# The state's product in 32x32 tiles, and the out product split around the scores

## The chip, the cores and the metric

One NeuronCore of one Trainium2 chip runs the kernel. The metric is the device time of one execution in microseconds (us). The engines are TensorE (PE in the rows, its weight loads PEld), VectorE (DVE), ScalarE (ACT), GpSimd (POOL) and SyncE (SP), which issues the DMAs.

## What is computed

A layer norm of x feeds two branches, whose results are added to x: a retention layer (8 heads of 32, a decaying causal product of q, k and v, a group norm per head, a gate, an out product) and a feed-forward layer whose inputs and weights are first rounded to blocks of FP4. x is 8 sequences of 1024 rows of 256, all in fp32.

```python
xn = _layernorm(x)
# retention
Q = _xpos(jnp.einsum('bse,hed->bhsd', xn, W_Q))
K = _xpos(jnp.einsum('bse,hed->bhsd', xn, W_K), downscale=True)
V = jnp.einsum('bse,hed->bhsd', xn, W_V)
scores = jnp.einsum('bhsd,bhtd->bhst', Q, K) * D[None]      # D: gamma**(s-t) where s >= t
Y = jnp.einsum('bhst,bhtv->bhsv', scores, V)
Yn = ((Y - mu) / jnp.sqrt(var + EPS)).reshape(b, s, h * dv) * gn_weight + gn_bias
attn = silu(xn @ W_G) * Yn @ W_O
# feed-forward, fp4(.) rounds blocks of 16 to a grid
h = silu(fp4(xn) @ fp4(w_gate).T) * (fp4(xn) @ fp4(w_up).T)
out = x + attn + fp4(h) @ fp4(w_down).T
```

## The kernel before, in words

The 8192 rows are cut into 64 tiles of 128 rows; eight tiles in a row are the chunks of one sequence. One step `i` of the program works on several tiles at once: the products into q, k, v, the gate, and gate/up for tile i, the inner products of the retention and the quantising of h for tile i-1, the down and out products for tile i-2, the last addition for tile i-3, and the layer norm of tiles ahead. Each engine has its own hand-written order of these pieces (`step(i)` in each engine's block), and semaphores hold them together. Nothing is scheduled by a tool: what stands earlier in an engine's `step` is issued earlier.

The retention goes chunk by chunk. Decay and position are folded into tables, so a chunk's output is (masked scores) x v plus (state) x q, where the state is the running sum of k x v over the chunks before. For the first chunk of a sequence the sum is empty, so 56 of the 64 tiles have a state's product; the last chunk's sum is not needed, so 56 add to it. Heads are in two groups g of four heads r. In one group the state is four blocks of 32x32. The kernel before sums them compactly (`state_sum`, VectorE, line 670), and ScalarE spreads them over the diagonal of a 128x128 matrix per group (`state`, lines 791 to 798), the rest of which is cleared once by GpSimd. TensorE then multiplies with one full 128x128 matmul per group (line 926). The matmul of the masked scores with v (line 961) adds into the same PSUM area; its output has 32 columns of the array per head. The scores themselves (line 1080) use 32 rows of the array per head.

The PSUM banks are shared by time: banks 2 to 5 (`quad[:, 0:4]`) hold the gate/up and v/gate products, then the scores, then in banks 4 and 5 the retention's output (`b_yT`) and in banks 2 and 3 the turned h. VectorE masks the scores in two halves, `masked1` (line 705, banks 4 and 5) at the end of step i-1 and `masked0` (line 581, banks 2 and 3) early in step i; TensorE may write h's transposes into banks 2 and 3 only after `masked0`.

TensorE's order from the v/gate product to the masked scores' product, in the kernel before: v/gate product (lines 899 to 901, into `quad`), the rest of the down product (1053 to 1064), the first two thirds of the out product (1069, 1070), the scores (1080), the last third of the out product (1087); then, next step: the q/k product (899 to 901, into `bank`), the state's product (926), the transposes of x (934), z (944) and h (949, 953), the masked scores x v (961), k x v (971), the down product (984, 985).

Four chains from other engines meet this order:

- z: ScalarE's silu of the gate (782) and copy of v (783) start when the v/gate product is done; its xT_hi (789) follows; GpSimd then makes xT_lo (471), x_shift (475), gate_gn (487) and z (432) in this order, and TensorE's transposes of z (944) wait for z.
- VectorE, from the scores: masked1 (705), the block maximum of x (570), the output's addition y_out (576, waits for `out_ready`, the end of the out product), masked0 (581), h_inv (583), qk_sin (589), xqT_lo (592), qk_cos (595).
- k x v (971) of TensorE waits for xqT_lo, whose bank it writes; GpSimd's rope addition (448) waits for qk_cos and for k x v.
- SP stores y_out when `summed` (line 576's semaphore) says so; TensorE's down product of the next tile (984) waits for `summed` too, as it writes the same bank.

Of the kernel before, what the change touches and what calls it, by code (L numbers as in the profile page):

```python
# [16 lines left out]
P = 128  # L17
B, S, D = 8, 1024, 256
H, HD = 8, 32
G = 2  # L20
# [22 lines left out]

def tables():

    pos = np.arange(S, dtype=np.float64)[:, None]
    pair = np.arange(HD) // 2
    scale = ((2 * pair + 0.4 * HD) / (1.4 * HD))[None, :]
    ang = pos * (1.0 / 10000.0 ** (pair / (HD // 2)))[None, :]
    log_gam = np.log(1.0 - np.exp(np.linspace(math.log(1.0 / 32), math.log(1.0 / 128), H)))  # L50
    cos, sin = [], []
    sign = np.where(np.arange(HD) % 2 == 0, -1.0, 1.0)[None, :]
    for way in (1, -1):
        for h in range(H):
            size = scale ** (way * pos / SCALE_BASE) * np.exp(way * pos * log_gam[h])
            cos.append((np.cos(ang) * size)[:, ::2])
            sin.append(np.sin(ang) * size * sign)
    by_chunk = lambda t: np.concatenate(t, 1).reshape(CHUNKS, P, -1).transpose(1, 0, 2)
    causal = np.tile((np.arange(P)[None, :] >= np.arange(P)[:, None])[:, None, :], (1, G, 1))

    by_head = np.eye(P) - np.kron(np.eye(HG), np.full((HD, HD), 1.0 / HD))
    return dict(cos=by_chunk(cos), sin=by_chunk(sin), causal=causal.reshape(P, G * P), ident=np.eye(P), by_head=by_head)


def block_kernel(nc, x, xT, w_qkvg_d, w_o, gn_d, w_gu_d, w_down_d, cos_d, sin_d, causal_d, ident_d, by_head_d, out):
# [3 lines left out]
    with ExitStack() as ctx:  # L69
# [71 lines left out]
        state_sum = sb("state_sum", [P, G * HD])  # L141
        state = sb("state", [P, D])
# [81 lines left out]
        summed = sem("summed")  # L224
        masked0 = sem("masked0")
        h_inverted = sem("h_inverted")
        rope_sin = sem("rope_sin")
# [56 lines left out]
        state_copy = sem("state_copy")  # L284
# [4 lines left out]
        st_ready = sem("st_ready")  # L289
# [3 lines left out]
        h1_turned = sem("h1_turned")  # L293
        yT_ready = sem("yT_ready")
# [10 lines left out]
        down_l0 = sem("down_l0")  # L305
        out_high = sem("out_high")
        s_ready = sem("s_ready")
        out_ready = sem("out_ready")
# [21 lines left out]
        def heads(ap):  # L330
            return ap.rearrange("p (h d) -> p h d", d=HD)

# [195 lines left out]
        def _(dve):  # L528
# [37 lines left out]
            def step(i):  # L566
# [4 lines left out]
                if exists(i - 3):  # L571
                    t = i - 3
                    dve.wait_ge(out_ready, t + 1)
                    if t >= 2:
                        dve.wait_ge(stored, 16 * (t - 1))
                    dve.tensor_tensor(y_out[:, t % 2, :], b_out, x_in[:, t % SLOTS, :], ALU.add).then_inc(summed, 1)
                if exists(i - 1):
                    t = i - 1
                    if t == 0:
                        dve.wait_ge(mask_landed, 16)  # L580
                    dve.tensor_tensor(probs[:, 0:2, :], quad[:, 0:2, 0:G * P], mask, ALU.mult).then_inc(masked0, 1)
                    dve.wait_ge(h_recip, t + 1)
                    dve.tensor_scalar(h_inv[:], h_rec[:], SIX, 1e12, ALU.mult, ALU.min).then_inc(h_inverted, 1)  # L583
                if exists(i):
# [30 lines left out]
                if exists(i + 2):  # L615
                    t = i + 2
                    if t == 0:
                        dve.wait_ge(cleared, 3)
# [46 lines left out]
                if exists(i - 1) and kept(i - 1):  # L665
                    t = i - 1
                    if t % CHUNKS == 0:
                        dve.tensor_copy(state_sum[:], b_kv[:, 0:G * HD]).then_inc(kv_add, 1)
                    else:
                        dve.tensor_tensor(state_sum[:], state_sum[:], b_kv[:, 0:G * HD], ALU.add).then_inc(kv_add, 1)  # L670
# [43 lines left out]
        def _(act):  # L714
            def step(i):
# [74 lines left out]
                if exists(i - 1) and kept(i - 1):  # L790
                    t = i - 1
                    if t == 0:
                        act.wait_ge(cleared, 3)
# [82 lines left out]
            def load_functions():  # L876

                act.wait_ge(cleared, 3)
# [18 lines left out]
        def _(pe):  # L897
# [5 lines left out]
            def step(i):  # L903
# [17 lines left out]
                if exists(i - 1) and later(i - 1):  # L921
                    t = i - 1
# [17 lines left out]
                if exists(i - 2):  # L940
# [13 lines left out]
                    ins.then_inc(h1_turned, 1)  # L954
                if exists(i - 1):
                    t = i - 1
                    pe.wait_ge(masked0, t + 1)
                    for g in range(G):
                        for r in range(HG):
                            rows, head = slice(r * HD, (r + 1) * HD), (g * HG + r) * HD  # L960
                            ins = pe.matmul(b_yT[g][rows, :], val[:, head:head + HD], probs[:, r, g * P:(g + 1) * P],  # L961
                                            start=t % CHUNKS == 0, stop=True)
                    ins.then_inc(yT_ready, 1)
                if exists(i - 1) and kept(i - 1):
# [3 lines left out]
                    for g in range(G):  # L968
                        for r in range(HG):
                            rows, head = slice(r * HD, (r + 1) * HD), (g * HG + r) * HD  # L970
                            ins = pe.matmul(b_kv[rows, g * HD:(g + 1) * HD], qk[:, D + head:D + head + HD], val[:, head:head + HD],  # L971
# [77 lines left out]
                if exists(i - 2):  # L1049
# [16 lines left out]
                    if t == 0:  # L1066
                        pe.wait_ge(wo_low, 1)
                    for k in range(KD):
                        pe.matmul(b_out, zT_hi[:, k], w_out_hi[:, k], start=False, stop=False)
                        ins = pe.matmul(b_out, zT_hi[:, k], w_out_lo[:, k], start=False, stop=False)  # L1070
                    ins.then_inc(out_high, 1)
# [12 lines left out]
                if exists(i - 2):  # L1084
                    t = i - 2
                    for k in range(KD):
                        ins = pe.matmul(b_out, zT_lo[:, k], w_out_hi[:, k], start=False, stop=k == KD - 1)  # L1087
                    ins.then_inc(out_ready, 1)
# [101 lines left out]
def layouts(x, w_q, w_k, w_v, w_g, w_o, gn_w, gn_b, w_gate, w_up, w_down):  # L1190

    rows = lambda w: w.reshape(-1, P, w.shape[-1]).transpose(1, 0, 2)
    heads = lambda w: w.transpose(0, 2, 1).reshape(D, D)
    w_gu = [w[c * GW:min((c + 1) * GW, F)] for c in (2, 1, 0) for w in (w_gate, w_up)]
# [27 lines left out]
```

## Time and profile before

| what | value |
|---|---|
| median of 3 runs | 902.4 us (901.42 to 902.75) |
| the profiled execution | 902.86 us |
| its span, first to last instruction | 901.1 us |
| PE busy | 868.1 us, 96% |
| DVE busy | 834.8 us, 93% |
| POOL busy | 679.6 us, 75% |
| ACT busy | 495.2 us, 55% |
| mean granted TensorE clock | 0.991 |

A timeline row has the start in us, the duration in us, the engine, the line, the operation with output and inputs, and how many instructions were merged; in brackets the idle time in front and what ended it. An fp32 matmul appears as two records (x16 for eight matmuls), a transpose or an fp32r matmul as one. Matmuls overlap, and the duration of one includes its way through the array: what one costs is read from start to start, not from its duration.

### The profile page before, as it was taken

What the parts mean: (1) busy time and instruction counts of PE and PEld (TensorE: products, weight loads), DVE (VectorE), ACT (ScalarE), POOL (GpSimd) and SP (SyncE); (2) the same over time, 40 slices, a digit from 0 to 9 for tenths busy, and PEclk for the clock granted to TensorE, in tenths of its full rate; (3) what the DMA queues carried; (4) which work ended last, traced back from release to release, by engine and by line L of the source; (5) the groups of instructions that cost most, each with busy time, mean ns of one, the idle gap of its engine ahead of it and who ended that gap; (6) DMA issues with size and microseconds to landing.
All of it is one profiled execution on the core that took longest, in us unless ns stands there. A gap on an engine that the chain in (4) does not pass through costs nothing.

```text
span 901.1 us, 20383 instructions
## 1 busy us (share of the span) xinstructions
PE 868.1 (96%) x7698; PEld 763.9 (85%) x7698; DVE 834.8 (93%) x1883; ACT 495.2 (55%) x1370; POOL 679.6 (75%) x795
## 2 busy tenths in 40 slices
PE   2889999999999999999999999999999999999996
PEld 1768888888888888888888888888888888888885
DVE  7879999999999999999999999999999999999984
ACT  5655555555555555555555555555555555555542
POOL 4767787777778777777877877787787777778774
PEclk9899999999999999999999999999999999999999
DMA  9200110110111011011101101100110110110000
GB/s 339 73 1 19 36 37 19 36 37 22 32 36 36 19 37 36 20 35 36 33 23 36 36 19 37 36 31 25 36 37 19 36 37 24 31 37 12 8 13 18
DMA packets 30049, 33.62 MB, mean 37 GB/s; under 512 B 3328, under 2 KB 28672, under 8 KB 29696
## 3 DMA queue, kind: packets, MB, share of 16 engines
q1 hardware_dynamic: 29808, 32.26, 11.4%
q8 instruction: 61, 1.00, 0.5%
q14 instruction: 36, 0.29, 0.1%
q10 hardware_dynamic: 144, 0.07, 0.0%
HBM read 23.92 MB, written 8.39 MB: 36 GB/s over the span
## 4 chain that ended last, share of the span: by engine, by line
PE 93%; POOL 3%; DVE 2%; ACT 1%; issue 1%; DMA 0%; POOLq 0%; DVEq 0%
PE quad L899 12%; PE quad L901 12%; PE quad L900 12%; PE quad L1080 5%; PE quad L961 4%; PE quad L984 4%; PE bank L901 3%; PE bank L900 3%; PE bank L899 3%; PE bank L1017 3%; PE quad L1087 3%; PE quad L926 3%; PE quad L1064 3%; PE quad L985 2%; PE quad L949 2%; PE quad L953 2%
## 5 line engine op out<-in xcount | busy, mean ns | idle before, releaser
L899 PE MATMUL quad<-w_gu_hi,xqT_hi 128*128 128x512 f32 (+1 forms) x384 | 150.3, 391 | 0.9 <-DVE xqT_lo L592 0.9
L901 PE MATMUL quad<-w_gu_hi,xqT_lo 128*128 128x512 f32 (+1 forms) x384 | 144.4, 376 | 0.0
L900 PE MATMUL quad<-w_gu_lo,xqT_hi 128*128 128x512 f32 (+1 forms) x384 | 143.3, 373 | 0.0
L463 POOL TENSOR_TENSOR rstd<-var_eps,power 128x9 f32<-128x9 f32 x67 | 124.1, 1853 | 5.6
L452 POOL TENSOR_TENSOR x_quot<-xn,x_inv 128x256 f32<-128x256 f32 x64 | 40.4, 632 | 90.9 <-DVE x_inv L640 90.9
L471 POOL TENSOR_TENSOR xT_lo<-xT_in,xT_hi 128x256 fp32r<-128x256 f32 x64 | 47.4, 740 | 61.7 <-ACT xT_hi L789 61.7
L438 POOL TENSOR_TENSOR h_quot<-h,h_inv 128x704 f32<-128x704 f32 x64 | 88.8, 1388 | 6.3 <-DVE h_inv L583 1.3
L721 ACT ACTIVATE xqT_hi<-bank 128x256 fp32r<-128x256 f32 x64 | 24.6, 384 | 121.1 <-PE bank L934 121.1
L448 POOL TENSOR_TENSOR qk<-qk_cos,qk_sin 128x512 f32<-128x512 f32 x64 | 82.8, 1293 | 7.6 <-PE bank L971 0.9
L487 POOL TENSOR_TENSOR gate_gn<-gate,gn 128x512 f32<-128x512 f32 x64 | 83.3, 1301 | 0.2 <-ACT gate L782 0.2
L901 PEld LDWEIGHTS quad<-w_gu_hi,xqT_lo 128*128 128x128 f32 x384 | 72.5, 189 | 11.5
L899 PEld LDWEIGHTS quad<-w_gu_hi,xqT_hi 128*128 128x128 f32 x384 | 72.7, 189 | 8.9 <-issue 1.1
L900 PEld LDWEIGHTS quad<-w_gu_lo,xqT_hi 128*128 128x128 f32 x384 | 72.9, 190 | 8.6
L650 DVE SCALAR_TENSOR_TENSOR h_grid<-h_magic,h_diff 128x704 f16<-128x704 bf16 x64 | 76.5, 1196 | 0.0
L770 ACT ACTIVATE silu<-quad 128x512 f32<-128x512 f32 x64 | 38.3, 598 | 53.1 <-PE quad L901 53.1
L461 POOL TENSOR_SCALAR var_eps<-moments 128x9 f32<-128x9 f32 x67 | 60.3, 900 | 7.4 <-DVE moments L648 4.4
L705 DVE TENSOR_TENSOR probs<-quad,causal 128x512 f32<-128x512 f32 x64 | 44.2, 690 | 23.1 <-PE quad L1080 23.1
L744 ACT ACTIVATE y_sq<-bank 128x256 f32<-128x256 f32 x64 | 24.6, 384 | 74.5 <-PE bank L1011 74.4
L753 ACT ACTIVATE x_magic<-x_quot 128x256 bf16<-128x256 f32 x64 | 26.7, 417 | 70.3 <-POOL x_quot L452 70.3
L660 DVE TENSOR_TENSOR hq<-h_grid,h_scale 128x704 f32<-128x704 f16 x64 | 57.8, 902 | 0.1
L797 ACT ACTIVATE state<-state_sum 32x64 f32<-32x64 f32 x224 | 56.1, 250 | 1.9
L636 DVE SCALAR_TENSOR_TENSOR h_diff<-h_magic,h_quot 128x704 f32<-128x704 bf16 x64 | 57.1, 892 | 0.1
(178 smaller groups left out, 2953.6 us busy)
## 6 DMA issues: line engine op xcount, KB each, us to landing
x_in<-in_x_dram SPq DMA_DIRECT2D x64, 128.0 KB, 2.1
xT_in<-in_xT_dram SPq DMA_DIRECT2D x64, 128.0 KB, 2.2
out_dram<-y_out SPq DMA_DIRECT2D x64, 128.0 KB, 1.7
sin<-const_sin_dram SPq DMA_DIRECT2D x1, 1792.0 KB, 10.9
raw<-in_w_gu_dram SPq DMA_DIRECT2D x2, 512.0 KB, 6.5
w_qkvg<-in_w_qkvg_dram SPq DMA_DIRECT2D x1, 1024.0 KB, 7.3
cos<-const_cos_dram SPq DMA_DIRECT2D x1, 896.0 KB, 7.0
raw<-in_w_down_dram SPq DMA_DIRECT2D x2, 352.0 KB, 7.7
```

Of the source, the lines that this page charges most:

```text
L438: pool.tensor_tensor(blocks(h_quot[:]), blocks(h[:]), spread(h_inv[:]), ALU.mult).then_inc(h_divided, 1)
L448: pool.tensor_tensor(qk[:], qk_cos[:], qk_sin[:], ALU.add).then_inc(rope_add, 1)
L461: pool.tensor_scalar(var_eps[:], moments[:, 1:], EPS, None, ALU.add).then_inc(var_ready, 1)
L463: pool.tensor_tensor(rstd[:, (t + 3) % RING, 0:1 + H], var_eps[:], power[:], ALU.pow).then_inc(rstd_ready, 1)
L487: pool.tensor_tensor(gate_gn[:, t % 2, :, :], gate[:].unsqueeze(1).broadcast_to([P, 2, D]), gn[:], ALU.mult).then_inc(gate_scaled, 1)
L636: dve.scalar_tensor_tensor(h_diff[:], h_magic[:], LEAST, h_quot[:], ALU.max, ALU.subtract).then_inc(h_diffed, 1)
L650: dve.scalar_tensor_tensor(h_grid[:], h_magic[:], LEAST, h_diff[:], ALU.max, ALU.subtract).then_inc(h_gridded, 1)
L660: dve.tensor_tensor(blocks(hq[:, 0:F]), blocks(h_grid[:]), spread(h_scale[:]), ALU.mult).then_inc(h_quant, 1)
L797: ins = act.activation(tiles(state[:])[rows, :, rows], heads(state_sum[:])[rows], ACT.Copy)
L899: pe.matmul(out, hi[:, k], w_hi[:, k], start=start, stop=False)
L900: pe.matmul(out, hi[:, k], w_lo[:, k], start=False, stop=False)
L901: return pe.matmul(out, lo[:, k], w_hi[:, k], start=False, stop=stop)
```

## The change

The state keeps its compact form (`state` is now 64 columns wide and is what VectorE sums), ScalarE's spreading and GpSimd's clearing go away. Its product becomes eight matmuls, each on 32 rows and 32 columns of the array. So that the eight take eight different places, the heads of the second group are turned by one place within q and k (`ORDER` in the tables and the weights, `place` in the kernel): head r of group g reads rows of place (r + g) mod 4 and writes columns of place r. The product moves from behind the q/k product to between the transposes of h and the masked scores' product, and has no wait of its own.

On TensorE the scores now come before the first two thirds of the out product, and the last third moves behind the next step's q/k product, in front of the transposes of x and z. On VectorE the output's addition moves behind masked0 and h_inv.

```diff
+ORDER = [*range(HG), *(HG + (r - 1) % HG for r in range(HG))]
-        for h in range(H):
+        for h in ORDER:
...
-        state_sum = sb("state_sum", [P, G * HD])
-        state = sb("state", [P, D])
+        state = sb("state", [P, G * HD])
...
+        def quarter(r):
+            return slice(r * HD, (r + 1) * HD)
+        def place(g, r):
+            return quarter((r + g) % HG)
...
-            pool.memset(state[:], 0.0).then_inc(cleared, 1)
-            pool.wait_ge(cleared, 3)
+            pool.wait_ge(cleared, 2)
...
                     dve.tensor_reduce(x_max[:], blocks(xn[:, t % 2, :]), ...)
-                if exists(i - 3):
-                    t = i - 3
-                    dve.wait_ge(out_ready, t + 1)
...
                     dve.tensor_tensor(probs[:, 0:2, :], quad[:, 0:2, 0:G * P], mask, ALU.mult).then_inc(masked0, 1)
                     dve.wait_ge(h_recip, t + 1)
                     dve.tensor_scalar(h_inv[:], h_rec[:], SIX, 1e12, ALU.mult, ALU.min).then_inc(h_inverted, 1)
+                if exists(i - 3):
+                    t = i - 3
+                    dve.wait_ge(out_ready, t + 1)
...
-                if exists(i - 1) and kept(i - 1):          (ScalarE)
-                    act.wait_ge(kv_add, kept_upto(t))
-                    for r in range(HG):
-                        rows = slice(r * HD, (r + 1) * HD)
-                        ins = act.activation(tiles(state[:])[rows, :, rows], heads(state_sum[:])[rows], ACT.Copy)
-                    ins.then_inc(state_copy, 1)
...
(TensorE, behind the q/k product)
-                if exists(i - 1) and later(i - 1):
-                    pe.wait_ge(state_copy, kept_upto(t - 1))
-                    pe.wait_ge(masked1, t + 1)
-                    for g in range(G):
-                        ins = pe.matmul(b_yT[g], state[:, g * P:(g + 1) * P], qT[:, g, :], start=True, stop=False)
-                    ins.then_inc(st_ready, 1)
+                if exists(i - 3):
+                    t = i - 3
+                    for k in range(KD):
+                        ins = pe.matmul(b_out, zT_lo[:, k], w_out_hi[:, k], start=False, stop=k == KD - 1)
+                    ins.then_inc(out_ready, 1)
...
(TensorE, behind the transposes of h)
+                if exists(i - 1) and later(i - 1):
+                    for g in range(G):
+                        for r in range(HG):
+                            rows = place(g, r)
+                            ins = pe.matmul(b_yT[g][quarter(r), :], state[rows, g * HD:(g + 1) * HD], qT[rows, g, :], start=True, stop=False)
+                    ins.then_inc(st_ready, 1)
...
(TensorE, end of the step: the scores now stand in front of these)
                     for k in range(KD):
                         pe.matmul(b_out, zT_hi[:, k], w_out_hi[:, k], start=False, stop=False)
                         ins = pe.matmul(b_out, zT_hi[:, k], w_out_lo[:, k], start=False, stop=False)
                     ins.then_inc(out_high, 1)
-                if exists(i - 2):
-                    for k in range(KD):
-                        ins = pe.matmul(b_out, zT_lo[:, k], w_out_hi[:, k], start=False, stop=k == KD - 1)
-                    ins.then_inc(out_ready, 1)
```

## Rows read from the trace of the kernel before

**Rows 1.** The page, busy time, share of span and instructions of each engine.
```profile
PE 868.1 (96%) x7698; PEld 763.9 (85%) x7698; DVE 834.8 (93%) x1883; ACT 495.2 (55%) x1370; POOL 679.6 (75%) x795
```

**Rows 2.** Timeline of PE, a step with a state's product.
```profile
457.17 0.39 PE L901 MATMUL quad<-w_qkvg_hi,xT_lo 128*128 128x512 f32 x1
...
458.94 0.28 PE L1069 MATMUL quad<-w_out_hi,zT_hi 128*128 128x256 f32 x1
459.06 0.28 PE L1070 MATMUL quad<-w_out_lo,zT_hi 128*128 128x256 f32 x1
459.27 0.73 PE L1080 MATMUL quad<-qT,kT 32*128 32x128 f32 x16
...
461.66 0.61 PE L926 MATMUL quad<-qT,state 128*128 128x128 f32 x4
462.11 0.38 PE L934 MATMUL bank<-ident,xq 128*128 128x128 f32 x2
462.32 0.38 PE L944 MATMUL bank<-ident,z 128*128 128x128 f32 x2
462.54 0.49 PE L949 MATMUL quad<-ident,hq 128*128 128x128 f32 x3
...
463.29 0.64 PE L961 MATMUL quad<-probs,val 128*32 128x128 f32 x16
463.86 0.39 PE L984 MATMUL quad<-w_dn_hi,hT_hi 128*128 128x256 f32 x1
```

**Rows 3.** Timeline of PE, the next step, whose tile is a sequence's first chunk (line 926 absent).
```profile
470.29 0.39 PE L901 MATMUL quad<-w_qkvg_hi,xT_lo 128*128 128x512 f32 x1
...
474.78 0.38 PE L934 MATMUL bank<-ident,xq 128*128 128x128 f32 x2
475.05 0.44 PE L944 MATMUL bank<-ident,z 128*128 128x128 f32 x2
475.32 0.49 PE L949 MATMUL quad<-ident,hq 128*128 128x128 f32 x3
```

**Rows 4.** Timeline of POOL, z in these two steps.
```profile
461.13 0.74 POOL L432 TENSOR_TENSOR z<-y_part,gate_gn 128x256 f32<-128x256 f32 x1
...
474.26 0.74 POOL L432 TENSOR_TENSOR z<-y_part,gate_gn 128x256 f32<-128x256 f32 x1
```

**Rows 5.** Line 432's instructions: duration ns min/median/max.
```profile
L432 POOL TENSOR_TENSOR z<-y_part,gate_gn x64: 720/739/755, 65.8 to 892.2; 128x256 f32<-128x256 f32 x64
```

**Rows 6.** Timeline of PE in windows of under 0.1 us: masked scores' product beginning.
```profile
449.85 0.27 PE L953 MATMUL quad<-ident,hq 128*128 128x128 f32 x1
450.06 0.30 PE L961 MATMUL quad<-probs,val 128*32 128x128 f32 x1
...
450.06 0.32 PE L961 MATMUL quad<-probs,val 128*32 128x128 f32 x4
...
450.06 0.43 PE L961 MATMUL quad<-probs,val 128*32 128x128 f32 x8
...
450.06 0.54 PE L961 MATMUL quad<-probs,val 128*32 128x128 f32 x12
```

**Rows 7.** Timeline of ACT, the step of group 2.
```profile
457.96 0.47 ACT L783 ACTIVATE val<-quad,rstd 128x256 f32<-128x256 f32 x1
...
458.63 1.04 ACT L797 ACTIVATE state<-state_sum 32x64 f32<-32x64 f32 x4
```

**Rows 8.** Timeline of DVE, the step of group 2.
```profile
460.07 0.69 DVE L705 TENSOR_TENSOR probs<-quad,causal 128x512 f32<-128x512 f32 x1 [0.38 <-PE quad L1080]
...
461.00 0.41 DVE L576 TENSOR_TENSOR y_out<-quad,x_in 128x256 f32<-128x256 f32 x1
461.33 0.68 DVE L581 TENSOR_TENSOR probs<-quad,causal 128x512 f32<-128x512 f32 x1
...
462.02 0.74 DVE L589 SCALAR_TENSOR_TENSOR qk_sin<-bank,rstd,sin 128x512 f32<-128x512 f32 x1
462.94 0.42 DVE L592 TENSOR_TENSOR xqT_lo<-bank,xqT_hi 128x256 fp32r<-128x256 f32 x1 [0.18 <-ACT xqT_hi L721]
```

**Rows 9.** Timeline of PE and POOL, the last tile's step.
```profile
882.60 0.68 PE L926 MATMUL quad<-qT,state 128*128 128x128 f32 x4 [0.47 <-DVE probs L705]
...
883.56 1.39 POOL L438 TENSOR_TENSOR h_quot<-h,h_inv 128x704 f32<-128x704 f32 x1 [1.28 <-DVE h_inv L583]
```

More of the change, by code:

```diff
@@ L293, in block_kernel @@
         h1_turned = sem("h1_turned")
+        st_ready = sem("st_ready")
         yT_ready = sem("yT_ready")
@@ L583, in step @@
                     dve.tensor_scalar(h_inv[:], h_rec[:], SIX, 1e12, ALU.mult, ALU.min).then_inc(h_inverted, 1)
+                if exists(i - 3):
+                    t = i - 3
+                    dve.wait_ge(out_ready, t + 1)
+                    if t >= 2:
+                        dve.wait_ge(stored, 16 * (t - 1))
+                    dve.tensor_tensor(y_out[:, t % 2, :], b_out, x_in[:, t % SLOTS, :], ALU.add).then_inc(summed, 1)
                 if exists(i):
@@ L617, in step @@
                     if t == 0:
-                        dve.wait_ge(cleared, 3)
+                        dve.wait_ge(cleared, 2)
                     dve.wait_ge(x_stats, t + 1)
@@ L667, in step @@
                     if t % CHUNKS == 0:
-                        dve.tensor_copy(state_sum[:], b_kv[:, 0:G * HD]).then_inc(kv_add, 1)
+                        dve.tensor_copy(state[:], b_kv[:, 0:G * HD]).then_inc(kv_add, 1)
                     else:
-                        dve.tensor_tensor(state_sum[:], state_sum[:], b_kv[:, 0:G * HD], ALU.add).then_inc(kv_add, 1)
+                        dve.tensor_tensor(state[:], state[:], b_kv[:, 0:G * HD], ALU.add).then_inc(kv_add, 1)
                 if exists(i):
@@ L876, in load_functions @@
             def load_functions():
-                act.wait_ge(cleared, 3)
+                act.wait_ge(cleared, 2)
                 act.activation(scratch[:], power[:], ACT.Silu)
@@ L959, in step @@
                         for r in range(HG):
-                            rows, head = slice(r * HD, (r + 1) * HD), (g * HG + r) * HD
-                            ins = pe.matmul(b_yT[g][rows, :], val[:, head:head + HD], probs[:, r, g * P:(g + 1) * P],
+                            head = (g * HG + r) * HD
+                            ins = pe.matmul(b_yT[g][quarter(r), :], val[:, head:head + HD], probs[:, (r + g) % HG, g * P:(g + 1) * P],
                                             start=t % CHUNKS == 0, stop=True)
@@ L969, in step @@
                         for r in range(HG):
-                            rows, head = slice(r * HD, (r + 1) * HD), (g * HG + r) * HD
-                            ins = pe.matmul(b_kv[rows, g * HD:(g + 1) * HD], qk[:, D + head:D + head + HD], val[:, head:head + HD],
+                            key, head = D + g * P + place(g, r).start, (g * HG + r) * HD
+                            ins = pe.matmul(b_kv[place(g, r), g * HD:(g + 1) * HD], qk[:, key:key + HD], val[:, head:head + HD],
                                             start=True, stop=True)
@@ L1065, in step @@
                     ins.then_inc(down_l0, 1)
-                    if t == 0:
-                        pe.wait_ge(wo_low, 1)
-                    for k in range(KD):
-                        pe.matmul(b_out, zT_hi[:, k], w_out_hi[:, k], start=False, stop=False)
-                        ins = pe.matmul(b_out, zT_hi[:, k], w_out_lo[:, k], start=False, stop=False)
-                    ins.then_inc(out_high, 1)
                 if exists(i):
@@ L1085, in step @@
                     t = i - 2
+                    if t == 0:
+                        pe.wait_ge(wo_low, 1)
                     for k in range(KD):
-                        ins = pe.matmul(b_out, zT_lo[:, k], w_out_hi[:, k], start=False, stop=k == KD - 1)
-                    ins.then_inc(out_ready, 1)
+                        pe.matmul(b_out, zT_hi[:, k], w_out_hi[:, k], start=False, stop=False)
+                        ins = pe.matmul(b_out, zT_hi[:, k], w_out_lo[:, k], start=False, stop=False)
+                    ins.then_inc(out_high, 1)
             def sources(m):
@@ L1193, in layouts @@
     heads = lambda w: w.transpose(0, 2, 1).reshape(D, D)
+    w_q, w_k = w_q[ORDER], w_k[ORDER]
     w_gu = [w[c * GW:min((c + 1) * GW, F)] for c in (2, 1, 0) for w in (w_gate, w_up)]
```

17 lines of the change are left out of this document (4 added, 13 removed).

## The prediction

> **What bounds the kernel now.** I read the page first: PE is busy 96% of the span, DVE 93%, POOL 75%, ACT 55% [rows 1]. Two engines close to full means that the totals decide nothing, so I went to the timeline of PE. In a step in the middle its instructions follow each other without a bracket, that is without idle time, and one step with a state's product takes 13.23 us: in every such step the same line starts 13.23 us later. PE sets the end there, and a change is worth what it does to PE's chain of starts. DVE has two gaps in such a step, 0.38 us in front of masked1 and 0.18 us in front of xqT_lo [rows 8], 0.56 us in all, so DVE has some 12.67 us of work and takes the bound if a step gets shorter than that.
>
> The next thing to read is which wait of PE would end late if something in front of it went away. The trace has this experiment in it: the first chunk of each sequence has no state's product, so that step shows PE with the 0.45 us already gone from the place that the change clears. There were seven such steps in the middle of the run and they all look like the one shown. In a step with the product, x's transposes start at 462.11, z's at 462.32, h's at 462.54: 0.43 us from x to h [rows 2]. POOL finished z at 461.13 + 0.74 = 461.87 [rows 4], 0.45 us before it is used. In the step without, z ends at 474.26 + 0.74 = 475.00, and PE had x's transposes at 474.78, z's at 475.05, h's at 475.32: 0.54 us [rows 3, 4]. So PE waits for z there, and it costs 0.54 - 0.43 = 0.11 us. z's chain is fixed to the v/gate product and not to PE's other work: from the last matmul of that product to the end of z it is 461.87 - 457.17 = 4.70 us in one step and 475.00 - 470.29 = 4.71 us in the other [rows 2 to 4].
>
> **The change part by part.** Steps are measured from the last v/gate matmul, 457.17 [rows 2].
>
> *The full-array state product leaves.* It starts at 461.66 and x's transposes at 462.11 [rows 2]: -0.45 us on PE's path.
>
> *The order of out product and scores.* Before: four out matmuls, scores, two out matmuls, q/k product. After: scores, four out matmuls, q/k product, two out matmuls. Between the v/gate product and x's transposes the same instructions run, with the same two changes of array tiling around the scores; only the state's product is missing. So the sum there is 0, and x's and z's transposes stand where rows 3 have them: z's wait of 0.11 us comes into each of the 56 steps. z's shortest execution took 0.02 us less than the median [rows 5], and DVE will stand still beside z (below), which may leave POOL freer; I take 0.10 us. That the scores come earlier by four out matmuls, 4 x 0.12 = 0.48 us (458.94 to 459.06 is one [rows 2]), needs v_copy: ACT's val ends at 457.96 + 0.47 = 458.43 [rows 7], the scores would start at 459.27 - 0.48 = 458.79 [rows 2]. That is 0.36 us of cover; if it were gone, PE would wait for what is missing.
>
> *The eight small products.* No row shows a matmul on 32 rows and 32 columns. The nearest is the masked scores' product (eight fp32 matmuls, 16 records, on four column places of the array). The narrow windows show how it runs [rows 6]: four records are begun at 450.06, the end of what is in flight moves from 0.32 to 0.43 to 0.54 us as four more come each time. As many records run abreast as there are different places, each rank of records takes 0.11 us, and being one of four costs 0.02 us more than being alone (0.30 and 0.32). The new product has eight places, so I take two ranks of eight: 0.43 us for two ranks, 0.03 for four more beside each other. In front of the masked scores' product PE changes its tiling: the last transpose starts at 449.85 and the product at 450.06, 0.21 us, where transposes follow each other at 0.11 us (three from 462.54 to h's second three take 0.33); this one is there before and after. The new one is a second change, between the small products and the masked scores' product. Such a change lets the new tiling begin 0.07 us before the modelled end of the last record (449.85 + 0.27 = 450.12 against 450.06 [rows 6]; 463.29 + 0.64 = 463.93 against 463.86 [rows 2]). So the product adds 0.43 + 0.03 - 0.07 = 0.39 us. Without a drain of the array between the two it is 2 x 0.11 = 0.22 us; with only four abreast, as in rows 6, and a drain it is what the masked scores' product takes, 463.86 - 463.29 = 0.57 us [rows 2]. The range is 0.22 to 0.57, and I take 0.39, as the three changes of tiling in rows 2 and 6 all show the drain (the third, into the scores, is 459.06 to 459.27, 0.21 us where an out matmul takes 0.12), and in rows 6 the number abreast is that of the places. The Trainium skill, TensorEngine Tiling (Array Packing), section Key Properties, says that changing the tiling mode, not just the tile, drains TensorE; the rows agree for the modes that they show (0.21 against 0.11 us), and no row has the pair needed here. By that rule the sum is the one taken.
>
> *ACT and POOL.* ACT loses four copies, 1.04 us a step [rows 7]; it has idle time and nothing that PE waits for stands behind them, since z's chain took the same 4.70 us in the step that lacks them. Worth 0. POOL loses one memset ahead of the first tile, 0.
>
> *The output's addition on VectorE.* It now waits for the last third of the out product, whose two matmuls end some 0.44 us before x's transposes' first result, about 4.7 us behind the v/gate product. DVE's masked1 to h_inv without y_out needs 462.02 - 460.07 - 0.33 = 1.62 us [rows 8] (0.33 is y_out's own, 461.00 to 461.33), and starts about 2.5 us behind, so DVE reaches y_out at 4.1 and stands for about 0.6 us; the two gaps of 0.38 and 0.18 us go in return. Queued behind it are qk_sin, xqT_lo and qk_cos: xqT_lo starts at about 5.7 (before: 462.94 - 457.17 = 5.77 [rows 2, 8]) so k x v and the rope addition, which wait for these two, see no difference. In a step without a state k x v may come up to 0.06 us late. masked0 ends earlier, so h's transposes keep their cover. SP's store starts 0.9 us later and no load waits for it, as the slots are eight deep.
>
> *The sum.* Per step -0.45 + 0.39 + 0.10 = +0.04 us. In the middle of the run 54 steps have it: +2.2 us. The first step with a state already waits for z, so the removal brings nothing there, and seven steps without one may lose 0.06: +0.3 together. At the end the state's product waited 0.47 us for masked1, and POOL's h_quot 1.28 us for h_inv [rows 9]; with the scores earlier and y_out out of the way masked0 and h_inv come 0.5 to 0.8 us earlier; what follows is held by h's transposes and the yT copy, so I count -0.5 us. Total +2.0 us on the profiled execution's 902.86 us (span 901.1 and 1.8 around it): 904.9. That execution lies 0.46 us above the median, 902.4, so by the median it is 904.4; I say 904.7.
>
> **The rivals.**
>
> *No drain between the two tilings* (the other side). The small products and the masked scores' product both use 32 columns, and if the array need not run empty between them the product is worth 0.22 instead of 0.39 us: 56 x 0.17 = 9.5 us less, 895.4 us. It decides from 0.35 us on: below that a step is shorter than before. For it: the column part of the tiling stays the same. Against it: every change of tiling in the rows has the drain.
>
> *Only four abreast.* If two of the eight that share rows of the array take turns, there are four ranks: 0.57 us, 56 x 0.18 = +10 us, 915 us. For it: the rows never show more than four. Against: rows 6 have four streams that each read all 128 rows at once, more than eight streams of 32 rows need.
>
> *The bank makes them take turns.* The four products of one group write one bank from four row places. If the array let only one row place write a bank at a time, two would run abreast (one for each bank): eight ranks, 0.39 + 6 x 0.11 = 1.05 us, +0.66 us a step, 56 of them 37 us: 942 us. No row shows four row places writing one bank: the scores give each place a bank of its own. The same page of the Trainium skill, section Gotcha 1: PSUM Pressure, says that different row tiles cannot access one PSUM bank at the same time, and leaves it to the software; here the four write different partitions of it. No run here shows it yet.
>
> *z's wait doesn't come*, because POOL's chain is faster by 0.1 us beside a DVE that stands still: 56 x 0.10 = 5.6 us less, 899.3 us. Against it: its shortest z was only 0.02 us faster [rows 5].
>
> **How the numbers follow.** Forecast 904.7 (903 to 906.5): 0.62. No drain 0.15; four abreast 0.12; bank 0.04; z free 0.05; something else 0.02. The range 895.0 to 908.0 reaches over the forecast, the missing drain and the free z, and leaves out four abreast and the bank, 0.16 to 0.18. 0.2% is 1.8 us, about what a measurement of this kernel can tell from no change. The forecast's own part lies around that line: 0.34 slower, 0.28 the same. With the others: faster 0.21, same 0.28, slower 0.51; no change and a small loss are hard to tell apart here.
>
> **What would show it.** In the trace after: 16 records of the small product in two ranks, about 0.39 us from their start to that of the masked scores' product; x's to h's transposes 0.54 us in every step; a bracket of about 0.6 us in front of y_out and none in front of masked1; steps of 13.27 us. A distance of 0.22 us says that there is no drain, 0.57 that four run abreast, about 1 us that the bank serves one. The forecast is wrong in sign if the distance is under 0.35 us, or if z's transposes don't wait.

## The result

| | before | after |
|---|---|---|
| median of 18 runs each | 902.37 us (901.26 to 904.34) | 903.77 us (902.75 to 905.53) |
| ratio, 95% interval | | 1.0019 [1.0013, 1.0026] |
| the profiled execution | 902.86 us | 905.53 us |
| its span | 901.1 us | 903.7 us |
| mean granted TensorE clock | 0.991 | 0.988 |

The change costs 1.4 us, 0.13 to 0.26%; the forecast was 904.7 with a range of 895 to 908. The profiled execution of after is the longest of its 18, so single steps of the two traces are compared below, and whole times only by the medians.

Busy time on the page of after, as in [rows 1]:

```profile
PE 870.4 (96%) x8370; PEld 748.6 (83%) x8370; DVE 844.5 (93%) x1883; ACT 450.5 (50%) x1146; POOL 679.2 (75%) x794
```

PE has 672 records more (56 steps with 16 records instead of 4) and is busy for only 2.3 us more. ACT loses the 224 copies. DVE shows 9.7 us more with the same instructions: one of them now contains a wait (below).

The timeline of PE in after, a step with a state's product, and at the end the same line one step on; before is [rows 2]:

```profile
458.81 0.39 PE L900 MATMUL quad<-w_qkvg_hi,xT_lo 128*128 128x512 f32 x1
...
460.44 0.73 PE L1079 MATMUL quad<-qT,kT 32*128 32x128 f32 x16
...
463.06 0.40 PE L923 MATMUL quad<-w_out_hi,zT_lo 128*128 128x256 f32 x2
463.30 0.38 PE L931 MATMUL bank<-ident,xq 128*128 128x128 f32 x2
463.57 0.44 PE L941 MATMUL bank<-ident,z 128*128 128x128 f32 x2
463.84 0.49 PE L946 MATMUL quad<-ident,hq 128*128 128x128 f32 x3
464.17 0.49 PE L950 MATMUL quad<-ident,hq 128*128 128x128 f32 x3
464.59 0.45 PE L958 MATMUL quad<-qT,state 32*32 32x128 f32 x16
464.97 0.64 PE L966 MATMUL quad<-probs,val 128*32 128x128 f32 x16
...
471.96 0.39 PE L900 MATMUL quad<-w_qkvg_hi,xT_lo 128*128 128x512 f32 x1
```

From x's transposes to h's are 463.84 - 463.30 = 0.54 us, as in [rows 3], and 0.53 to 0.55 us in every step in the middle of after; [rows 2] has 0.43. GpSimd's z of the same step:

```profile
462.77 0.74 POOL L440 TENSOR_TENSOR z<-y_part,gate_gn 128x256 f32<-128x256 f32 x1
```

z is done at 463.51, 0.45 us before its use in the kernel before, and here just when x's two transposes have been issued (463.30 + 0.22 = 463.52); z's transposes start at 463.57, and h's come 0.27 us behind them instead of 0.22. No bracket marks this: a wait of 0.1 us is seen only from start to start. The small product takes 464.97 - 464.59 = 0.38 us up to the start of the masked scores' product.

One step says little about hundredths, so I took the starts of PE's lines in the 35 steps in the middle that have a state's product and add to the state, in both traces, each counted from the last v/gate matmul:

| start, us behind the last v/gate matmul | before | after |
|---|---|---|
| scores | 2.108 | 1.628 |
| x's transposes | 4.940 | 4.488 |
| z's transposes | 5.158 | 4.754 |
| h's transposes, first three | 5.377 | 5.030 |
| state's product | 4.493 | 5.778 |
| masked scores x v | 6.125 | 6.155 |
| k x v | 6.586 | 6.616 |
| last v/gate matmul of the next step | 13.233 | 13.280 |

x's transposes come 0.452 us earlier; from x's to h's 0.542 instead of 0.437 us, +0.105; from h's to the masked scores' product 1.125 instead of 0.748, +0.377, which is the small product's own distance (6.155 - 5.778). That is +0.030 at the masked scores' product. Another 0.017 us comes behind k x v, for which no run gave a cause. Together +0.047 a step. Steps without a state's product went from 12.902 to 12.897 us. From the last v/gate matmul of the first step to that of the last step it is 837.48 instead of 834.89 us, +2.59; 0.39 of this is the second step alone, the first with a state's product (13.280 instead of 12.893 us).

VectorE in the same step of after; before is [rows 8]:

```profile
461.23 0.69 DVE L713 TENSOR_TENSOR probs<-quad,causal 128x512 f32<-128x512 f32 x1
462.22 0.42 DVE L578 TENSOR_REDUCE x_max<-xn 128x16 f32<-128x256 f32 x1 [0.30 <-ACT xn L807]
462.56 0.68 DVE L583 TENSOR_TENSOR probs<-quad,causal 128x512 f32<-128x512 f32 x1
463.16 0.40 DVE L585 TENSOR_SCALAR h_inv<-h_rec 128x44 f32<-128x44 f32 x1
463.50 0.42 DVE L591 TENSOR_TENSOR y_out<-quad,x_in 128x256 f32<-128x256 f32 x1
...
464.50 0.41 DVE L600 TENSOR_TENSOR xqT_lo<-bank,xqT_hi 128x256 fp32r<-128x256 f32 x1
```

The waits of after (engine, line, for whom: us in total, times, the longest):

```profile
DVE x_max L578 <- ACT xn L807: 17.8, 55, 1.4
DVE h L684 <- ACT silu L778: 14.4, 52, 4.0
POOL qk L456 <- PE bank L976: 8.2, 48, 0.8
```

masked1 has no idle time in front any more, and y_out has none either, where I had foreseen 0.6 us. The idle time is elsewhere: 17.8 / 55 = 0.32 us in front of x_max, 14.4 / 52 = 0.28 us in front of h. And h_inv's record is 0.40 us long, where it was 0.17 us with the same 44 columns: y_out starts at 463.50, just behind the end of the last third of the out product (463.06 + 0.40), and I read the extra 0.23 us as y_out's wait, laid to the instruction in front.

### The profile page after: what moved, and what is told of

Same layout as the page of the kernel before. It is cut to its first block, busy times and chain, and to the rows that moved or that the text cites. A ratio compares the mean times of both kernels' runs of the same rounds, so it can differ in the third digit from the quotient of the medians.

```text
span 903.7 us, 21445 instructions
## 1 busy us (share of the span) xinstructions
PE 870.4 (96%) x8370; PEld 748.6 (83%) x8370; DVE 844.5 (93%) x1883; ACT 450.5 (50%) x1146; POOL 679.2 (75%) x794
## 4 chain that ended last, share of the span: by engine, by line
PE 93%; POOL 3%; DVE 2%; ACT 1%; issue 1%; DMA 0%; POOLq 0%; DVEq 0%
PE quad L900 12%; PE quad L898 12%; PE quad L899 12%; PE quad L1079 5%; PE quad L966 4%; PE quad L989 4%; PE bank L900 3%; PE bank L899 3%; PE bank L898 3%; PE bank L1022 3%; PE quad L1088 3%; PE quad L990 3%; PE quad L1069 2%; PE quad L946 2%; PE quad L950 2%; PE bank L941 2%
## 5 line engine op out<-in xcount | busy, mean ns | idle before, releaser
L807 ACT ACTIVATE xn<-x_in,x_shift,rstd 128x256 f32<-128x256 f32 x64 | 38.5, 601 | 78.6 <-POOL x_shift L483 78.6
L684 DVE TENSOR_TENSOR h<-silu,quad 128x512 f32<-128x512 f32 x64 | 43.9, 686 | 15.0 <-ACT silu L778 14.4
```

## The experiments

The theory is that of the prediction, with the sizes of the trace of after: z's wait takes back 0.105 us a step, the product's two ranks and one drain 0.377 of the 0.452 us that were cleared. Its rivals are that VectorE's new waits or the order of the scores, not z, carry the loss; that the small product's time is not a matter of ranks and a drain; and that the tiles bring nothing, wherever they stand. Ratios are against before, with their 95% intervals; medians of before beside them were 902.5 to 902.7 us, and each kernel ran 2 to 12 times.

**1. z's transposes behind h's, in after.** z then has 0.65 us more.

```diff
 (TensorE)
-                    pe.wait_ge(z_ready, t + 1)
-                    ...  transposes of z, z_turned
                     ...  transposes of h
+                    pe.wait_ge(z_ready, t + 1)
+                    ...  transposes of z, z_turned
 ...
 (ScalarE: zT_hi behind hT_hi; VectorE: zT_lo behind hT_lo)
+                    dve.wait_ge(z_high, t + 1)
```

> The changed kernel, with the transposes of z behind those of h on TensorE (ScalarE's zT_hi and VectorE's zT_lo move behind h's parts in the same way). Theory: the changed kernel pays 0.109 us a step for z, which comes 0.05 us after TensorE is ready for it; 0.66 us of h's transposes in front of z cover that. Steps of 13.277 become 13.17 us, 62 steps: -6.8 us. In the last step h's transposes no longer queue behind the late z: about -1.3 us more. So about 895.7 us. Rival 1: the 0.11 us between x's and h's transposes is no wait for z but the price of whatever group of transposes comes there; then steps stay at 13.28 and only the end gains, 902.5. Rival 2: the wait goes and another one of the same size comes (h's first part waits for masked0, or k x v for xqT_lo): steps stay at 13.25 or more.

Measured: 898.95 us, 0.9951 [0.9939, 0.9964], and steps of 13.187 us where after has 13.280. Its timeline of PE:

```profile
460.55 0.38 PE L932 MATMUL bank<-ident,xq 128*128 128x128 f32 x2
460.77 0.49 PE L945 MATMUL quad<-ident,hq 128*128 128x128 f32 x3
461.10 0.49 PE L949 MATMUL quad<-ident,hq 128*128 128x128 f32 x3
461.42 0.38 PE L953 MATMUL bank<-ident,z 128*128 128x128 f32 x2
461.74 0.45 PE L961 MATMUL quad<-qT,state 32*32 32x128 f32 x16
462.11 0.65 PE L969 MATMUL quad<-probs,val 128*32 128x128 f32 x16
```

The wait is gone: each group of transposes follows the one in front at 0.11 us for each transpose, and a step gains 0.093 of the 0.105 us. The trace of after has a step that agrees: in its last but one z is not late (0.436 us from x's to h's transposes), and that step takes 13.187 us too. So z's wait is what after loses by. The time of 895.7 was not reached. From the first step to the last the trace is 5.1 us shorter than that of after, where 6.8 were expected: steps with a state's product gained 0.093 instead of 0.107 us, and steps without one got longer (12.924 instead of 12.897 us) where 12.79 was expected. There k x v starts 0.483 us behind the masked scores' product instead of 0.461, and y's transposes 1.121 us behind the gate/up product instead of 1.05. In each of these steps in the middle k x v starts 0.05 us behind the end of xqT_lo, which VectorE makes as early as in after, and y's transposes 0.15 us behind the end of zT_lo, which the edit moved back; the kernel of experiment 8 has the same two distances, and steps with a state's product have 0.41 and 0.43. I read both as waits: a new wait in the place of the one removed. The kernel beats both before and after.

**2. The same move in before.** In before z is there 0.45 us ahead of its use, so nothing should be gained in steps with a state's product.

> The kernel before with the same move of z's transposes. Theory: there z has 0.45 us in hand in the 54 steps with a state's product, so their 13.233 us stay; only the seven steps without one gain 0.11 (0.8 us) and the end about 1.3: 900.3 us. If z's place were worth something by itself (the rival), the gain would be that of the run on the changed kernel, 8 us.

Measured: 902.31 us, 0.9997 [0.9987, 1.0007]. Steps with a state's product stay at 13.233 us, as the theory has it. The gain in the other steps turned into a loss, 13.058 instead of 12.902 us. The timelines of PE and DVE in one of them, and the wait:

```profile
475.07 0.38 PE L935 MATMUL bank<-ident,xq 128*128 128x128 f32 x2
475.48 0.55 PE L948 MATMUL quad<-ident,hq 128*128 128x128 f32 x3
...
474.42 0.42 DVE L576 TENSOR_TENSOR y_out<-quad,x_in 128x256 f32<-128x256 f32 x1
474.75 0.68 DVE L581 TENSOR_TENSOR probs<-quad,causal 128x512 f32<-128x512 f32 x1
...
PEld quad L948 <- DVE probs L581: 2.2, 8, 0.3
```

masked0 ends at 475.43 and h's transposes start at 475.48: with y_out in front of masked0 the mask is next in line behind z, 0.19 us later than PE would come. So with y_out in front of masked0 the mask is late as soon as z is out of the way. No run has experiment 1 with y_out in its old place, so what y_out's new place is worth there was only argued; experiment 3 shows it for after.

**3. y_out back in front of masked0, in after.** This tells what the third part of the change, y_out's new place, does.

```diff
+                    dve.wait_ge(out_ready, t + 1)
+                    ...  y_out, summed
                     ...  masked0, h_inv
-                    dve.wait_ge(out_ready, t + 1)
-                    ...  y_out, summed
```

> The changed kernel with VectorE's addition of the output in front of masked0 again. Theory: the addition can't start before the last third of the out product is done, 4.7 us behind the v/gate product; masked0 behind it then ends at 5.7 instead of 4.4, and h's transposes, which stand at 5.03, wait for it: +0.8 us in 63 steps, about 954 us. This is the price of moving the last third alone. Rival: masked0 has enough in hand, or VectorE makes the time up, and the steps stay at 13.28: 904 us.

Measured: 952.32 us, 1.0547 [1.0521, 1.0572]; steps of 14.045 us. DVE, PE and the waits of this kernel:

```profile
470.17 0.42 DVE L584 TENSOR_TENSOR y_out<-quad,x_in 128x256 f32<-128x256 f32 x1 [0.86 <-PE quad L923]
470.51 0.68 DVE L589 TENSOR_TENSOR probs<-quad,causal 128x512 f32<-128x512 f32 x1
...
471.24 0.55 PE L946 MATMUL quad<-ident,hq 128*128 128x128 f32 x3 [0.58 <-DVE probs L589]
...
DVE y_out L584 <- PE quad L923: 55.4, 63, 2.1
PEld quad L946 <- DVE probs L589: 50.9, 62, 1.1
```

VectorE stands 0.86 us for the last third of the out product, masked0 is queued behind it, and PE stands 0.58 us for masked0: a PE that waits for VectorE that waits for PE. 62 such waits of its weight loads are 50.9 us, and against after the kernel loses 48.6. With the last third of the out product behind the q/k product, y_out has to stand behind masked0.

**4. The scores back behind the first two thirds of the out product**, once in after and once in the kernel of experiment 1.

```diff
 (TensorE, end of the step)
-                    ...  scores
                     ...  first two thirds of the out product, out_high
+                    ...  scores
```

> The changed kernel with the scores behind the first two thirds of the out product again (TensorE's end of the step as before; the rest of the change stays). Theory: between the v/gate product and x's transposes the same work runs in either order, and masked0 would be done 0.4 us before h's transposes need it: nothing moves, 903.8 us (903 to 904.5). Rival: with the state's product gone from in front of them, h's transposes need the earlier scores: masked0 comes late and each step is 0.1 to 0.4 us longer, 910 us or more.

> The version with z's transposes behind h's, and the scores behind the first two thirds of the out product again. Theory: here h's transposes come 0.32 us earlier, at 4.71 us behind the v/gate product with their weights asked for at 4.6, and masked0 would be done at 4.60: a step stays within 0.06 us of 13.187, 899 to 902.5 us. Rival: if the earlier scores carry the gain, h waits as it does in the kernel before with z moved, whose steps without a state's product lost 0.19 us there: 63 x 0.19, 911 us.

Measured: 904.97 us, 1.0025 [1.0015, 1.0034], and 898.46 us, 0.9947 [0.9929, 0.9965]; steps of 13.285 and 13.174 us (13.280 and 13.187 with the scores in front). The first is a little over what was expected, but both intervals overlap with those of the kernels that they are to be compared with. The scores' place is worth nothing that these runs can tell: a step is 0.005 us longer in one pair and 0.013 shorter in the other, and that VectorE gets the scores earlier brings nothing.

**5. Four places instead of eight.** Without the turn of the second group both groups use the four tiles on the diagonal.

```diff
-ORDER = [*range(HG), *(HG + (r - 1) % HG for r in range(HG))]
+ORDER = [*range(H)]
-            return quarter((r + g) % HG)
+            return quarter(r)
 ...  (the masked scores' product reads probs[:, r] to match)
```

> The changed kernel without the turn of the second group's heads: head r of both groups uses rows and columns of place r, so the eight small products have four places of the array instead of eight. Theory: as many records run abreast as there are different places, each rank takes 0.11 us; four ranks instead of two, and the distance from the small product to the masked scores' product goes from 0.378 to 0.57 us: +0.19 us in 56 steps, +10.8 us, 914.6 us. Rival: the array works through the records at its own rate whatever the places are: the distance stays 0.38 and the time 903.8.

Measured: 914.64 us, 1.0134 [1.012, 1.0147]; steps of 13.473 us. **6. Eight products that read all 128 rows** (their result sums four heads and is not the reference's): the same tiling as that of the masked scores' product.

```diff
-    ins = pe.matmul(b_yT[g][quarter(r), :], state[rows, g * HD:(g + 1) * HD], qT[rows, g, :], start=True, stop=False)
+    ins = pe.matmul(b_yT[g][quarter(r), :], state[:, g * HD:(g + 1) * HD], qT[:, g, :], start=True, stop=False)
```

> The changed kernel, whose small product reads all 128 rows instead of 32 (so each head's result sums over four heads; this part of the result is not the reference's): eight matmuls of 128 rows and 32 columns, the tiling of the masked scores' product behind it. Theory: no change of tiling between the two, so no drain, but four places only: 4 x 0.109 = 0.44 us instead of 0.378, +0.06 us in 56 steps, +3.3 us, 907.1 us. Rival, the drain is there between any two groups of matmuls: 0.57 us, +10.8, 914.6. Rival, the drain is small change and the rows read make the price: 0.38 or less.

Measured: 907.92 us, 1.0056 [1.0042, 1.0069]; steps of 13.325 us. The timelines of PE in these two kernels, four places first:

```profile
468.11 0.64 PE L958 MATMUL quad<-qT,state 32*32 32x128 f32 x16
468.68 0.65 PE L966 MATMUL quad<-probs,val 128*32 128x128 f32 x16
```

```profile
464.20 0.64 PE L958 MATMUL quad<-qT,state 128*32 128x128 f32 x16
464.66 0.62 PE L966 MATMUL quad<-probs,val 128*32 128x128 f32 x16
```

On the mean of the steps in the middle the distance to the masked scores' product is 0.569 us with four places, 0.461 with 128 rows, 0.377 in after. The first two have four ranks of four, and differ by the change of tiling behind them: 0.108 us is the drain. The starts of the single records show the rest. In both kernels the second rank starts 0.133 us behind the first and each further one 0.109 behind the one in front; from the last rank to the masked scores' product it is 0.218 us with four places and 0.109 with 128 rows. So a rank is 0.109 us and the drain as much again. In after it is 0.133 us to the second rank and 0.244 from there on: a rank, the drain, and 0.026 for the four more records that a rank of eight has. Windows of under 0.1 us, as in [rows 6], show the ranks, with four places:

```profile
468.11 0.42 PE L958 MATMUL quad<-qT,state 32*32 32x128 f32 x8
...
468.11 0.53 PE L958 MATMUL quad<-qT,state 32*32 32x128 f32 x12
```

And in after:

```profile
464.59 0.34 PE L958 MATMUL quad<-qT,state 32*32 32x128 f32 x8
...
464.59 0.45 PE L958 MATMUL quad<-qT,state 32*32 32x128 f32 x16
```

In after eight records run abreast and end 0.34 us behind the start, the other eight 0.11 us later; with four places it is four more in each 0.11 us.

**7. The small product alone, at the old place** behind the q/k product, with the rest of before but for the turned heads and ScalarE's spreading, which is gone.

```diff
 (TensorE, behind the q/k product)
-                    pe.wait_ge(state_copy, kept_upto(t - 1))
+                    pe.wait_ge(kv_add, kept_upto(t - 1))
                     pe.wait_ge(masked1, t + 1)
                     for g in range(G):
-                        ins = pe.matmul(b_yT[g], state[:, g * P:(g + 1) * P], qT[:, g, :], start=True, stop=False)
+                        for r in range(HG):
+                            rows = place(g, r)
+                            ins = pe.matmul(b_yT[g][quarter(r), :], state[rows, g * HD:(g + 1) * HD], qT[rows, g, :], start=True, stop=False)
```

> The kernel before with the small product alone: eight matmuls on 32x32 places, the turned heads, no spreading by ScalarE, but at the old place behind the q/k product, with its two waits, and out product, scores and y_out in the old order. Theory: at the old place the product costs two drains of its own, one behind the q/k product (its last matmul ends 0.40 us after its start, the small product begins 0.07 earlier, 0.10 us more than now) and one in front of x's transposes, plus 0.06 us for the first transposes' weights: from the q/k product to z's transposes 0.98 us where it is 0.90 now, +0.08 us in 56 steps, and z, which then has even more time, never waits: 907.0 us. Rival: the small tiles are cheaper by themselves (0.22 us for two ranks instead of 0.45), and only the new place spoils it: 0.2 us a step less, 891 us.

Measured: 907.64 us, 1.0056 [1.0039, 1.0073]; steps of 13.340 us, 0.107 more than before.

```profile
462.68 0.40 PE L900 MATMUL bank<-w_qkvg_hi,xT_lo 128*128 128x512 f32 x1
463.01 0.45 PE L928 MATMUL quad<-qT,state 32*32 32x128 f32 x16
463.38 0.44 PE L936 MATMUL bank<-ident,xq 128*128 128x128 f32 x2
463.66 0.38 PE L946 MATMUL bank<-ident,z 128*128 128x128 f32 x2
```

From the last q/k matmul to the product it is 0.33 us where such matmuls follow each other at 0.23: the drain again, 0.1 us. Another lies behind the product: to x's transposes it is 0.378 us, as much as to the masked scores' product in after, two ranks and a drain. And from x's transposes to z's it is 0.274 us instead of 0.218 on the mean, which the expectation had put down to the transposes' weights and no run takes apart. From the last q/k matmul to z's transposes that is 0.98 instead of 0.90 us; another 0.027 us come behind k x v and stay open. Between products on the full array the small tiles pay for two changes of tiling, and are slower than the two full matmuls.

**8. The full product at the new place**, in the kernel of experiment 1, with ScalarE's spreading and the heads not turned: the counterpart of 7, as it changes the tiles and leaves the place.

```diff
 (TensorE, behind the transposes, kernel of experiment 1)
+                    pe.wait_ge(state_copy, kept_upto(t - 1))
+                    pe.wait_ge(masked1, t + 1)
                     for g in range(G):
-                        for r in range(HG):
-                            ...  eight small matmuls
+                        ins = pe.matmul(b_yT[g], state[:, g * P:(g + 1) * P], qT[:, g, :], start=True, stop=False)
```

> The version with z's transposes behind those of h, and in it the state's product as in the kernel before: ScalarE spreads the state, two full 128x128 matmuls, heads not turned; it stands at the new place, in front of the masked scores' product. All else as in that version (898.95 us). Theory: the full product costs 0.447 us wherever it stands and brings no change of tiling; the small one costs 0.377 with its drain; so 0.07 us a step more, 56 steps, +3.9 us, 902.9 us: that difference is all that the small tiles bring by themselves. Rival: the small tiles carry the gain and without them most of it goes, 906 us or more; or, on the other side, ScalarE's spreading and the place are worth nothing and the small tiles neither: 899 us.

Measured: 901.57 us, 0.9991 [0.9982, 1.0001]; steps of 13.240 us, 0.053 more than with small tiles.

```profile
461.22 0.38 PE L954 MATMUL bank<-ident,z 128*128 128x128 f32 x2
461.44 0.61 PE L961 MATMUL quad<-qT,state 128*128 128x128 f32 x4
461.98 0.65 PE L969 MATMUL quad<-probs,val 128*32 128x128 f32 x16
```

From z's transposes to the masked scores' product it is 0.758 us instead of 0.689 on the mean. With full matmuls one change of tiling lies on this way, with the small product there are two: the price of the small tiles is one drain here, where it was two at the old place, and their two ranks are short enough to save 0.069 us with it. 0.016 us of that is given back around the gate/up product, which no run explains. In neither kernel does PE wait for ScalarE's spreading. The tiles are worth 2.6 us at this place (901.57 - 898.95) and cost 5 at the old one. After has them at the right place, and z's wait in front (0.105 us a step) takes more than they bring.

## Why the prediction was right, and where it was not

*The full product's removal* was put at -0.45 us and measured -0.452.

*z's wait* was put at +0.10 and measured +0.105; about half of it is that z's transposes start late, the other half that h's follow them at a greater distance. The step that carried it was the look at the tile that lacks the product already: [rows 3] is this change on PE's side. Experiment 1 took the wait away and got 0.093 us of it back; experiment 2 showed it isn't there in before. The rival that z's wait stays away is out.

*The small product* was put at 0.39 and measured 0.377 us, with two ranks and a drain as the working had it. The parts were each found alone: a rank 0.109 (I had 0.11), four more records beside each other 0.026 (I had 0.03), the drain 0.108 between 32x32 and 128x32 (experiments 5 and 6; I had 0.10 from the transposes, 0.21 against 0.11). The rival without a drain is out by experiment 6: without a change of tiling four ranks take 0.461 us, two less would be 0.24, and after's two take 0.377. The rival of four abreast is experiment 5 itself, 914.64 us where I gave it 915. The bank's taking turns is out: eight records run abreast that write two banks, four row places into each. The Trainium skill, TensorEngine Tiling (Array Packing), section Gotcha 1: PSUM Pressure, which forbids different row tiles one bank at the same time, did not show as time in this case, where the four write different partitions of it. The rule of its section Key Properties, that a change of the tiling mode drains the array, holds in the runs for the pair that no row had: 0.569 against 0.461 us.

*The order of scores and out product* was put at 0, and experiment 4 found nothing.

*The sum* was +0.04 us a step and +2.2 in the middle, with +0.3 for the first step with a state's product and the steps without one. Measured from the first step to the last were +2.59: 0.39 in the first step with a state's product, where, as foreseen, the removal brings nothing, and 2.20 in all others. Of the 0.047 us a step the three terms give 0.030; the 0.017 behind k x v are in no term, and that the sum came so close is in part luck. The -0.5 at the end came as -0.76: counted from the last step's last v/gate matmul (878.86 in before, 881.64 in after) the last z's transposes start at 14.15 us in before and 13.39 in after. The bracket in front of the last state's product is gone, and 0.29 us stand in front of h's transposes, for masked0. Before:

```profile
893.01 0.69 PE L944 MATMUL bank<-ident,z 128*128 128x128 f32 x2 [4.75 <-POOL z L432]
```

After:

```profile
885.41 0.55 PE L946 MATMUL quad<-ident,hq 128*128 128x128 f32 x3 [0.29 <-DVE probs L583]
...
895.03 0.69 PE L941 MATMUL bank<-ident,z 128*128 128x128 f32 x2 [4.64 <-POOL z L440]
```

From there to the end it is 8.70 instead of 8.05 us, beside a lower clock (last section), so the profiled execution gives most of that gain back. The medians differ by 1.4 us, and the sum was 2.0.

*VectorE* was the part that the prediction had wrong. "DVE reaches y_out at 4.1 and stands for about 0.6 us" counted VectorE's own instructions and forgot that x_max needs xn, which ScalarE makes from GpSimd's x_shift, and that chain, like z's, is fixed to the v/gate product. So VectorE stands 0.30 us for xn, and only some 0.23 for the out product. That xqT_lo comes at the same time as before was right: 464.50 - 458.81 = 5.69 us, 5.77 before. That the rope addition sees no difference was not: GpSimd waits for k x v in 48 steps, 0.17 us each. These errors cost nothing as PE waits for none of it, but the same blind spot came back in experiments 1 and 2: xqT_lo and masked0 on VectorE were late where I had counted on PE to gain all of z's wait in the steps without a state's product.

## What to carry to other kernels

Count the changes of tiling before using small tiles: the same eight matmuls cost 5 us between products on the full array, where they bring two changes, and saved 2.6 us beside a product that is tiled already, where they bring one. Before work is taken from the path of the bounding engine, look for a step of the trace in which it is missing by nature (here the first chunk of each sequence): it shows what waits next, and of what size. And give the chain that is next its time first: moving z's transposes by 0.65 us turned a loss of 1.4 us into a gain of 3.6.

## What the runs showed of the hardware

The end of the kernel varies with TensorE's clock by as much as the whole change. PE waits 4.6 us there for the last z. The windows of before (stretch, length, busy time and count of PE, PEld, DVE, ACT, POOL, granted clock, DMA share, GB/s):

```profile
892.50:896.20 3.70, 3.19 (x14) 2.85 (x15) 0.63 (x2) 1.37 (x3) 0.46 (x1) 0.54 0.10 35
896.20:901.06 4.86, 2.28 (x19) 2.08 (x17) 1.31 (x4) 0.00 (x0) 0.00 (x0) 1.00 0.08 27
```

And of after:

```profile
894.90:898.30 3.40, 3.27 (x14) 2.93 (x15) 0.71 (x3) 1.37 (x3) 0.08 (x1) 0.50 0.11 39
898.30:903.70 5.40, 2.85 (x19) 2.65 (x17) 1.23 (x4) 0.00 (x0) 0.00 (x0) 0.82 0.07 24
```

Behind that wait the granted clock is at its lower level, 1.2 GHz (0.50 of 2.4), is 1.00 in the whole second stretch of before, and 0.82 on the mean in that of after, where the same 19 matmuls take 2.85 instead of 2.28 us. The 18 executions of after lie in two groups, six at 905.1 to 905.5 us with a mean clock of 0.988, and twelve at 902.8 to 904.1 with 0.991 to 0.998. Why one execution gets its clock back later than the other stays open.
